# Writing projected queries and keys to memory in dimension-major rows

## What was changed

The columns of the query and key weights, and their biases, are put in the order (dimension, key head) instead of (key head, dimension). So partition `d * 8 + g` of `q_h`, `q_l`, `k_h` and `k_l` holds what partition `g * 16 + d` held, which is the order of the rows in `q_dr` and `k_dr`. What is in memory after the writes, and the reads, are as before.

```diff
-sp.dma_start(q_dr[p, 0, :, :, :].rearrange("d g c -> g d c"), q_h[:, :].bitcast(F32)).then_inc(q_out, 16)
-sp.dma_start(q_dr[p, 1, :, :, :].rearrange("d g c -> g d c"), q_l[:, :].bitcast(F32)).then_inc(q_out, 16)
+sp.dma_start(q_dr[p, 0, :, :, :].rearrange("d g c -> (d g) c"), q_h[:, :].bitcast(F32)).then_inc(q_out, 16)
+sp.dma_start(q_dr[p, 1, :, :, :].rearrange("d g c -> (d g) c"), q_l[:, :].bitcast(F32)).then_inc(q_out, 16)
...
-sp.dma_start(k_dr[p, 0, :, :, :].rearrange("d g s -> g d s"), k_h[:, :].bitcast(F32)).then_inc(k_out, 16)
-sp.dma_start(k_dr[p, 1, :, :, :].rearrange("d g s -> g d s"), k_l[:, :].bitcast(F32)).then_inc(k_out, 16)
+sp.dma_start(k_dr[p, 0, :, :, :].rearrange("d g s -> (d g) s"), k_h[:, :].bitcast(F32)).then_inc(k_out, 16)
+sp.dma_start(k_dr[p, 1, :, :, :].rearrange("d g s -> (d g) s"), k_l[:, :].bitcast(F32)).then_inc(k_out, 16)
...
+    def by_dim(w):
+
+        return w.reshape(w.shape[0], -1, KVH, HD).transpose(0, 1, 3, 2).reshape(w.shape)
...
-        "wq": rows(by_head(a["L0_xattn_Wq"])),
-        "wk": rows(a["L0_xattn_Wk"]),
+        "wq": rows(by_dim(by_head(a["L0_xattn_Wq"]))),
+        "wk": rows(by_dim(a["L0_xattn_Wk"])),
...
-        "bq": np.broadcast_to(by_head(a["L0_xattn_bq"].reshape(1, H)), (L, H)),
-        "bk": a["L0_xattn_bk"].reshape(P, 1),
+        "bq": np.broadcast_to(by_dim(by_head(a["L0_xattn_bq"].reshape(1, H))), (L, H)),
+        "bk": by_dim(a["L0_xattn_bk"].reshape(1, P)).reshape(P, 1),
```

## The program it belongs to

```python
NH, KVH, HD = 32, 8, 16              # 32 query heads, 8 key heads, 16 dimensions
q = hidden_state @ Wq + bq           # (16, 100, 512)
k = encoder_hidden_state @ Wk + bk   # (16, 361, 128)
v = encoder_hidden_state @ Wv + bv
q = q.reshape(b, l, KVH, GROUPS, HD).transpose(0, 2, 3, 1, 4)
k = k.reshape(b, s, KVH, HD).transpose(0, 2, 1, 3)
...
scores = einsum('bkgld,bksd->bkgls', q, k) * scale + mask
out = softmax(scores) @ v
...
return layernorm(out @ Wo + bo + hidden_state) * gamma + beta   # goes to a second attention layer
```

## The kernel as it stood

| | |
|---|---|
| median of three runs | 667.99 us (666.31 to 673.47) |
| span of the profiled execution | 672.3 us |
| TensorE matmul (PE) busy | 643.7 us, 96% |
| VectorE (DVE), ScalarE (ACT), GpSimd (POOL) busy | 494.6, 396.1, 397.9 us |
| chain that ended last, by engine | PE 75%, DMA 9%, issue 5%, POOL 4% |
| chain through `k_dr<-k_l`, through `qs<-q_dr` | 2%, 2% |
| PE and its weight load idle until `qs<-q_dr` landed | 0.6 and 1.0 us in all |
| SyncE waiting for `k_dr<-k_l` to land | 46.8 us in 15 waits, longest 5.3 us |

### Its profile

The page is one execution under the profiler, slowest core; times in us unless marked ns, Lnnn a source line. Parts: engine busy times, 40 slices in busy tenths (PEclk is TensorE's granted clock), DMA queues, the critical chain, the costliest instruction groups (busy, mean ns, idle before and its releaser), DMA issues.

```text
span 672.3 us, 11851 instructions
## 1 busy us (share of the span) xinstructions
PE 643.7 (96%) x3756; PEld 472.5 (70%) x3756; DVE 494.6 (74%) x1453; ACT 396.1 (59%) x588; POOL 397.9 (59%) x254
## 2 busy tenths in 40 slices
PE   3999899999999999999999999999999999999887
PEld 2656567777767878777777778787777777756454
DVE  2259488887778787878787878878787888785742
ACT  3314477766657666756766676766566656665321
POOL 7344568766465766667665657576666567563220
PEclk9999799999999999999999999999999999999999
DMA  8687564765574766767474747667675755443212
GB/s 290 226 185 213 127 174 136 194 187 126 145 238 110 229 155 195 165 183 194 137 215 128 238 106 240 135 200 172 189 175 158 203 138 151 121 101 117 88 45 71
DMA packets 47355, 110.93 MB, mean 165 GB/s; under 512 B 10095, under 2 KB 31663, under 8 KB 46783
## 3 DMA queue, kind: packets, MB, share of 16 engines
q1 hardware_dynamic: 47294, 110.19, 59.4%
HBM read 87.29 MB, written 22.46 MB: 163 GB/s over the span
## 4 chain that ended last, share of the span: by engine, by line
PE 75%; DMA 9%; issue 5%; POOL 4%; SPq 2%; DVE 2%; ACT 2%; POOLq 0%; DVEq 0%; ACTq 0%
PE mx_ps L750 11%; PE work L709 10%; PE work L710 10%; PE work L711 10%; PE o_ps L766 8%; PE work L823 6%; PE work L874 5%; PE sc_ps L737 3%; PE sc_ps L730 3%; PE sc_ps L738 3%; DMA qs<-mt_l 3%; PE work L779 3%; POOL pr L3948 2%; DMA k_dr<-k_l 2%; DMA qs<-q_dr 2%
## 5 line engine op out<-in xcount | busy, mean ns | idle before, releaser
L2406 DVE CUSTOM_DVE_ANT_0 mx_ps<-mx_ps,mask_n 100x361 f32<-100x361 f32 x512 | 271.6, 543 | 70.6 <-PE mx_ps L750 65.7
L3948 POOL TENSOR_TENSOR pr<-pr,mask_t 128x800 f32<-128x800 f32 x124 | 236.8, 1917 | 76.3 <-ACT pr L3252 75.9
L750 PE MATMUL mx_ps<-ks,qs 96*100 96x362 f32 x512 | 181.9, 369 | 0.9 <-DMA qs<-q_dr 0.6
L3259 ACT ACTIVATE pr<-pr 128x1200 f32<-128x1200 f32 x128 | 149.5, 1206 | 9.4 <-POOL pr L3948 5.4
L3252 ACT ACTIVATE pr<-sc_ps 128x800 f32<-128x800 f32 x124 | 104.0, 839 | 77.8 <-PE o_ps L766 51.0
L750 PEld LDWEIGHTS mx_ps<-ks,qs 96*100 96x100 f32 x512 | 84.4, 166 | 39.0 <-DVE mx L2406 11.3
L2392 DVE TENSOR_TENSOR pr<-sc_ps,mask_t 128x400 f32<-128x400 f32 x124 | 70.9, 572 | 24.6 <-PE sc_ps L730 14.3
L3960 POOL TENSOR_TENSOR c_l<-cT,c_h 128x1448 fp32r<-128x1448 f32 x16 | 53.4, 3338 | 51.4 <-ACT c_h L3284 51.4
L766 PE MATMUL o_ps<-pr,va 128*32 128x400 f32 (+1 forms) x768 | 73.0, 514 | 0.0
L2406 DVE DVE_READ_ACCUMULATOR2_ANT mx<- 100x1 f32 x512 | 72.3, 141 | 0.0
L823 PEld LDWEIGHTS work<-late 128*128 128x128 f32 (+1 forms) x384 | 49.7, 191 | 7.0 <-issue 5.9
(11 more groups left out here) (163 smaller groups left out, 1223.4 us busy)
## 6 DMA issues: line engine op xcount, KB each, us to landing
qs<-q_dr SPq DMA_DIRECT2D x64, 200.0 KB, 4.3
ks<-k_dr SPq DMA_DIRECT2D x128, 96.0 KB, 3.7
late<-in_ctx SPq DMA_DIRECT2D x16, 768.0 KB, 7.2
cT<-in_ctxT SPq DMA_DIRECT2D x16, 724.0 KB, 5.4
late<-in_ctxT SPq DMA_DIRECT2D x16, 724.0 KB, 6.0
o_dr<-o_s SPq DMA_DIRECT2D x30, 200.0 KB, 3.5
xT<-in_xT SPq DMA_DIRECT2D x16, 200.0 KB, 3.9
q_dr<-q_h SPq DMA_DIRECT2D x16, 200.0 KB
```

What stands on the lines that cost most here:

```text
L750: nc.tensor.matmul(mx_ps[0:L, n % 2, 0:SP2], qs[p][0:TERMS, g, L * j:L * (j + 1)], ks[p][0:TERMS, g, 0:SP2], start=True, stop=True).then_i ...
L2406: V.tensor_tensor_reduce(out=src, in0=src, in1=mask_n[p][:, :], scale=1.0, scalar=-3.0e38, op0=ALU.add, op1=ALU.max, accum_out=mx[p][:, n: ...
L3259: A.activation(t, t, ACT.Exp).then_inc(ex_ok, 1)
L3948: G.tensor_tensor(t, t, mask_t[p][:, 1:3, :].unsqueeze(2).to_broadcast([P, 2, J, L]), ALU.add).then_inc(sc_pool, 1)
```

## Measured

New time over old: 0.9939, so faster.

The changed kernel took 665.03 us (median of 11 runs, 663.00 to 668.66) against 669.72 us for the kernel before (11 runs, 666.31 to 676.68). The ratio is 0.9939, with a 95% interval of 0.9916 to 0.9962: 0.6% faster. That is 4.7 us by the medians and about 4.1 us by the ratio. The profiled execution after has a device time of 664.92 us and a span of 662.9 us.

A forecast was written before the change was run, and what follows sets the result against it. TensorE was taken to bound the steady stretch, with gains only at the start: 1.2 us from issues plus 1.3 us from landing, 2.5 us off 667.99. Forecast 665.5 us, range 660.5 to 669.0.

The forecast's parts named there:

- Four issues shorter by 0.30 us give 1.2 us: At the start, the four query and key writes each hold SyncE's queue 0.30 us less, taking 1.2 us off the path.
- The start as the path, with all of the 2.5 us: Start, where nothing overlaps: 1.2 us from shorter issues plus 1.3 us from landing, the chain running through the first key write.
- the 1.3 us that were allowed for the landing: First key write at the start: about a third of the at most 4.0 us its landing could shrink.
- The landing may also shrink: First key write, 7.53 us to land: gain bounded at 4.0 us by the plain store's 3.5 us; 1.3 us taken.
- Nearly all of that is off the path: SyncE's issue saving, 1.2 us a batch and 19 us over 16 batches, mostly brings stacks earlier to a TensorE not waiting.
- The way to the other side, maxima landing later: Earlier stacks collide with context loads; TensorE idles half a microsecond per batch, about 676 us; slower by over 1%: chance 0.07.

## Review

### Why the prediction came out right, and where its sum did not

**The main cause is the outer size of the writes' pattern; that it acts through a later landing is the reading that the traces favour.** With partitions in the order (key head, dimension), a write was a pattern of 8 by 16 rows; in the order (dimension, key head) it is 128 rows. A kernel whose writes were patterns of 16 by 8 rows, scattered in memory and with issues of 0.55 to 0.60 us, was as fast as the change: 665.23 us, a ratio of 0.9917 (0.9888 to 0.9946), where the change had 0.9939 (0.9916 to 0.9962). So neither the cheaper issue nor the neighbouring rows make the gain. From the issue of a batch's low key write to the first read that waits for it, the median was 4.4 us before, 2.8 us with 16 by 8 rows and 2.1 us after the change; SyncE's wait for the key write fell from 46.8 us to 24.4 and to 19.1 us.

The packet counts fit a spread over more engines: 511 small packets more for 64 writes, about 8 for each write, and 255 more when only 32 writes were changed. Where each of the 64 writes was split in two, 64 transfers more brought 1,026 packets more, 16 each. The Trainium skill, "DMA: Bandwidth & Descriptors", section "Why a DMA increments its semaphore by 16 and not by 1", says that a transfer runs on the largest number of engines up to 16 that divides the slowest dimension of both access patterns, and that each engine used posts one increment. By it the old writes had 8 engines and the new ones have 16. The counts agree; no row here names the engines.

Point by point:

- *Time and direction.* 665.5 us was forecast and 665.03 us measured. That it came out so near is in part luck. The forecast started from a median of three runs, 667.99 us, which eight more made 669.72 us, and it put the gain at 2.5 us where 4.7 us were measured by the medians; the two errors, 1.7 and 2.2 us, nearly cancel.
- *"Four issues shorter by 0.30 us give 1.2 us."* This step failed. The medians of the four issues fell from 2,492 to 1,637 ns together, 0.86 us in a batch, and they bought nothing that shows: the scattered 16 by 8 kernel kept 2,340 ns and had the same time. The time of issues may not be free in general; with each write split in two, at 4,648 ns in a batch, the kernel took 671.81 us, but there the number of transfers doubled too.
- *The start as the path, with all of the 2.5 us.* This step failed too. The first read did start sooner: it came 7.60 us after the issue of the last key write before, and 6.19 us after it now, about the 1.3 us that were allowed for the landing. But TensorE's matmuls had waited only 0.6 us there for the reads of the staged queries, and a pair of its matmuls behind those reads starts at 55.27 us before, at 55.24 us in a second execution, and at 55.34 us after: nothing of it shows. What the first batches gained lies behind it, where TensorE waits for the row maxima. Nor was it the key write's own form that counted there: with the keys alone changed the first read came 7.35 us after the issue, with the queries alone 6.74 us.
- *"The landing may also shrink."* The right term, in the wrong place. The key write lands sooner in the steady batches too (the reads behind it started 2.09 us after its issue, not 4.47 us); the prediction looked at rows and bytes alone and took no account of the outer size.
- *"Nearly all of that is off the path."* True of the long steady stretch, 36.77 against 36.78 us for a batch. Not true of the first batches: from the first to the second group of value products (`o_ps`, 24 matmuls that follow the exponentials) the kernel took 14.0 us where it had taken 14.5 to 16.2 us.
- *The way to the other side, maxima landing later.* The opposite came: the median landing of the row maxima, a small transfer, went from 2.4 to 1.8 us.

How a late landing becomes time is known in part: through the small transfers of the row maxima, which TensorE waits for. In the profiled execution before, the maxima of the first batch took 8.35 us to land, TensorE stood idle for 2.47 us, and its granted clock, 1.00 up to 74 us, was 0.50 from 76 to 82 us, behind that idle time, the lower of its two levels (1.2 GHz); 24 value products took 3.96 us in place of 2.15 us. A second execution of the same kernel lost less there (6.58 us, and 75.89 instead of 78.91 us to the first value products). This landing goes with the form of the key writes, but not with it alone: it took 3.6 to 3.9 us in the three kernels with whole key writes of an outer size of 16 or 128, and 7.1 us where each write was split in two. With the 768 KB load that stood ahead of these maxima moved behind them, they landed in 1.8 us, and the time did not move clear of noise (ratio 0.9997, 0.9970 to 1.0023); the second execution shows what they cost. From the pair of matmuls at 55 us to the first value products it took 20.65 us, where five kernels without this wait took 19.6 to 19.7 us; that 1 us, or 0.15% of the time, is too little for that run to tell.

Half a microsecond more is lost at the next maxima, issued 2.6 to 2.9 us behind a key write: they landed in 3.1 to 3.4 us in all four traces with an outer size of 8 for the keys, and in 1.8 to 2.2 us in the four others. Together the two waits explain 1.3 us (second group at 90.35 against 89.04 us, the second execution before against the one after). Where the other 3 us lie, one trace of each kernel cannot tell, since the part behind it scatters by several us from execution to execution. Whether the queries' writes bring a share of their own is also open: with only the queries changed the ratio was 0.9967 (0.9934 to 1.0000), with only the keys 0.9932 (0.9899 to 0.9964), and the unchanged kernel run again gave 0.9966 (0.9931 to 1.0002).

### What to carry to other kernels

Read the outermost size of a transfer's pattern, not only its rows and bytes: 8 by 16 rows and 16 by 8 rows of the same data differed here in landing and in the kernel's time, and a permutation of weight columns made on the host was enough to change it. A small transfer that others wait for is the row to watch: the 6.2 KB of the maxima landed in 1.8 us with a 768 KB load out of their way and in 6.6 and 8.4 us behind it. Before a wait at the start is counted as a gain, look whether the bounding engine waits there: here a read that came 1.4 us sooner moved nothing, since TensorE had waited 0.6 us for it. Profile a kernel twice before explaining a gain of half a per cent; here one trace of the kernel before overstated it twofold.

### What was not expected of the hardware

- A transfer of 64 plain rows held SyncE for 0.56 to 0.60 us, one of 128 plain rows for 0.33 to 0.45 us (medians), so cutting each write in two took SyncE nearly three times as long to issue (4,648 against 1,637 ns in a batch). The runs don't say why.
- The packets under 512 bytes grew by 511 when the number of bytes and rows stayed, which fits a spread over more engines and can be read from the page alone.
- The store of the attention output, which was not changed, landed in 2.4 us instead of 3.5 us (medians). It goes with the key writes: 2.7 us with the keys alone changed and with 16 by 8 rows, 3.1 us with each write in two, 3.5 us with the queries alone, 3.7 us with the old writes and the context load moved, 3.9 us in the second execution of the kernel before.
